# Last two states in token halves, inputs and side work re-sorted over four engines, stores by tile

## The chip, the cores and the metric

One Trainium2 chip; the program runs on all 8 cores at once, each with its own 512 tokens. The time is device microseconds of the slowest core.

## The reference

The input x is (2, 2048, 256) in f32. Two blocks follow, each with a residual. The first is a state space layer, the second a mixture of eight experts with top 2 and a shared expert:

```python
xc = silu(conv4(layernorm(x)) + conv_b)              # causal, per channel
delta = softplus(xc @ Wd.T + bd); Bm = xc @ Wb.T; Cm = xc @ Wc.T   # 16 states
h = exp(-exp(log_a) * dt) * h + dt * x_t * b_t       # per token, channel, state
y = sum over states of h * c_t
x = x + (y * sigmoid(layernorm(x) @ Wg.T + bg)) @ Wo.T + bo
s = sigmoid(xn @ gate_w.T); sel = top2(s + expert_bias)     # xn = layernorm(x)
out = x + sum over sel of down_e(relu(up_e(s * xn))**2) + shared_down(relu(shared_up(xn))**2)
```

The expert products are in bf16.

## The kernel before

Each core owns the last 512 tokens of a window of 2048; the 1536 ahead of them serve only to give the value of each state at the start of the own tokens. Tokens go in four chunks of 512; chunk 0 is "near", chunks 1 and 2 are "far", chunk 3 is "own". Channels lie on the 128 partitions in DH = 2 halves, N = 16 states.

The work is a list of 64 units. Units 0 to 15 are near states, 16 to 47 far ones (two per state, one for each half of the channels), 48 to 63 own ones. Each unit is 128 x 1024 in f32 and needs two operands: a decay, exp(-A * sum of delta), which ScalarE makes (`decay`, L883 and L887), and an input u * B. The input comes in one of three ways, set by `PE_INPUT` and `DVE_INPUT`, and GpSimd for what is left: GpSimd (L670, L673) or VectorE (L1116, L1119) multiply u by a row of B that a DMA has spread over the partitions into one of two buffers `Bb` (L571); or TensorE multiplies the turned u (`uT`) by a diagonal of B (L1432), which GpSimd (L623) or, for states in `DIAG_ACT`, ScalarE (L863) makes. One operand is in PSUM, the other in the SBUF ring of 5. Near and far units are reduced on VectorE (L1127, L1130) to one value per channel; own units are scanned over the tokens (L1145). The scanned state goes to one of three buffers `hb`, is weighed by the row of C, on GpSimd for the states in `POOL_C` (L682), else on VectorE (L1160) with C spread by TensorE (L1458), into one of `P_RING` buffers, and TensorE sums the states in PSUM with the identity (L1467). Before, the last state alone is scanned and weighed in two halves of 256 tokens.

All other work (normalising, turning, convolution, projections, B and C) are steps, put by hand in the table `STEPS` between the units of each engine: an engine runs the steps of unit q, then the unit. "z" is the delta projection (L1360, L1362), "br" the projection to rows of B and C, stored to memory by SP (L556), "bt" and "ut" the turned B and u, "R" the running sum of delta, "soft" the softplus, "part" and "rest" the split of C into three bf16 parts, "fill" matmuls without use (L1474). Results of steps share banks 0 and 1. Each engine runs its list strictly in order, so a step that waits holds all behind it.

The tail: gate (L1201), output projection (L1512 bias, L1519), residual (L1206), statistics, normalising and turn in two token halves, the scores (L1537), shared expert up (L1547) and down (L1554), expert up (L1564), relu on ScalarE (L925), square (L1273), expert down (L1576), and the weighted sums on VectorE (L1280, L1286), then two stores by SP (L606). `shared_down((0, 1))` stands inside the loop of experts, after expert 2.

## Time and profile before

| what | us |
|---|---|
| median of 3 runs | 240.55 (238.61 to 245.15) |
| the profiled execution's own time | 240.17 |
| its span on core 6, the slowest | 238.4 |
| spans of the eight cores | 231.5 to 238.4 |
| busy: TensorE / VectorE / ScalarE / GpSimd | 203.0 / 188.4 / 151.4 / 109.6 |

The span runs from the first to the last instruction of one core. A busy TensorE is not TensorE at its peak: records of matmuls are pipelined and their ends are modelled; f32 products show as two records each, transposes as one. DMA issues are not counted as busy.

### The profile page before, as it was taken

What the parts mean: (1) busy time and instruction counts of PE and PEld (TensorE: products, weight loads), DVE (VectorE), ACT (ScalarE), POOL (GpSimd) and SP (SyncE); (2) the same over time, 40 slices, a digit from 0 to 9 for tenths busy, and PEclk for the clock granted to TensorE, in tenths of its full rate; (3) what the DMA queues carried; (4) which work ended last, traced back from release to release, by engine and by line L of the source; (5) the groups of instructions that cost most, each with busy time, mean ns of one, the idle gap of its engine ahead of it and who ended that gap; (6) DMA issues with size and microseconds to landing.
All of it is one profiled execution on the core that took longest, in us unless ns stands there. A gap on an engine that the chain in (4) does not pass through costs nothing.

```text
span 238.4 us, 3376 instructions; the slowest of 8 cores (231.5 to 238.4 us)
## 1 busy us (share of the span) xinstructions
PE 203.0 (85%) x1096; PEld 140.2 (59%) x1096; DVE 188.4 (79%) x360; ACT 151.4 (63%) x232; POOL 109.6 (46%) x75
## 2 busy tenths in 40 slices
PE   8689274899899799949998898899768989999993
PEld 3242132367566583337797887698547865557672
DVE  3885669548987995898959889999999956648794
ACT  2486558596997699884999996842453005773550
POOL 1103200849922157709989937997993200000000
PEclk9999859599999999997999999999999999999999
DMA  4900243059899179453346450232040000000002
GB/s 140 299 12 0 73 70 88 14 81 143 120 125 150 21 137 291 88 98 88 92 99 125 186 129 8 80 96 37 7 44 3 0 0 0 0 4 1 0 3 88
DMA packets 8545, 18.11 MB, mean 76 GB/s; under 512 B 1104, under 2 KB 3664, under 8 KB 8400
## 3 DMA queue, kind: packets, MB, share of 16 engines
q1 hardware_dynamic: 6944, 14.47, 25.1%
q0 software_dynamic: 1152, 3.15, 9.4%
q10 hardware_dynamic: 432, 0.29, 0.4%
q8 instruction: 9, 0.15, 0.2%
q14 instruction: 8, 0.07, 0.1%
HBM read 20.26 MB, written 0.79 MB: 88 GB/s over the span
## 4 chain that ended last, share of the span: by engine, by line
PE 50%; DVE 15%; issue 11%; ACT 10%; DMA 6%; POOL 6%; ACTq 0%; DVEq 0%; POOLq 0%; SPq 0%
PE banks L1432 15%; DVE xin L1145 6%; PE banks L1352 5%; PE banks L1362 5%; PE banks L1467 4%; PE banks L1564 4%; PE banks L1576 4%; POOL ring L670 2%; PE banks L1310 2%; DMA Bb<-bc_far 2%; DMA small_s<-small 2%; PE banks L1554 2%; PE banks L1547 2%; DMA Bb<-bc_own 2%; ACT banks L887 2%
## 5 line engine op out<-in xcount | busy, mean ns | idle before, releaser
L1432 PEld LDWEIGHTS banks<-diag,uT 128*128 128x128 f32 x496 | 59.1, 196 | 11.9 <-issue 10.5
L1432 PE MATMUL banks<-diag,uT 128*128 128x128 f32 x496 | 60.8, 281 | 6.2 <-DVE ring L1130 5.5
L1130 DVE SCALAR_TENSOR_TENSOR ring<-banks,ring 128x1024 f32<-128x1024 f32 x32 | 38.0, 1221 | 9.0 <-ACT ring L883 3.6
L670 POOL TENSOR_TENSOR ring<-u,Bb 128x1024 f32<-128x1024 f32 x12 | 28.2, 2372 | 15.8 <-DMA Bb<-bc_far 14.4
L1467 PE MATMUL banks<-xn,ident 128*128 128x256 f32 x128 | 30.3, 383 | 2.8 <-POOL xn L682 1.7
L1467 PEld LDWEIGHTS banks<-xn,ident 128*128 128x128 f32 x128 | 23.9, 190 | 7.8 <-POOL xn L682 3.1
L887 ACT ACTIVATE banks<-delta_own,negA 128x512 f32<-128x512 f32 x20 | 13.0, 682 | 20.7 <-DVE xin L1145 20.7
L1127 DVE SCALAR_TENSOR_TENSOR ring<-banks,ring 128x512 f32<-128x512 f32 x32 | 20.5, 685 | 6.2 <-PE banks L1432 3.7
L623 POOL TENSOR_SCALAR_AFFINE_SELECT diag<-BT 128x512 f32<-128x512 f32 (+1 forms) x17 | 14.9, 881 | 20.4 <-ACT BT L797 15.6
L673 POOL TENSOR_TENSOR ring<-u_own,Bb 128x1024 f32<-128x1024 f32 x10 | 23.5, 2368 | 0.3 <-issue 0.3
L1145 DVE TENSOR_TENSOR_SCAN xin<-banks,h_first,ring 128x512 f32<-128x512 f32 (+1 forms) x20 | 23.3, 1210 | 0.0
L637 POOL TENSOR_TENSOR u<-delta,xc 128x512 f32<-128x512 f32 x6 | 9.6, 1600 | 22.5 <-DVE delta L1003 22.5
L682 POOL TENSOR_TENSOR xn<-xin,xc 128x1024 f32<-128x1024 f32 x6 | 14.1, 2355 | 10.2 <-PE banks L1467 5.1
L883 ACT ACTIVATE banks<-R,negA 128x1024 f32<-128x1024 f32 x16 | 17.3, 1107 | 2.2 <-DVE ring L1130 2.2
L925 ACT ACTIVATE xc<-banks 128x1024 bf16<-128x1024 f32 (+1 forms) x16 | 12.1, 806 | 9.6 <-PE banks L1564 8.4
L1362 PE MATMUL banks<-xc,wf 128*128 128x512 f32 x32 | 17.7, 679 | 0.0
L883 ACT ACTIVATE ring<-R,negA 128x1024 f32<-128x1024 f32 x16 | 17.5, 1138 | 0.0
L1352 PE MATMUL banks<-xpT,gate 128*128 128x512 f32 x24 | 13.2, 701 | 2.4 <-ACT xpT L748 2.4
L1145 DVE TENSOR_TENSOR_SCAN xin<-ring,h_first,banks 128x512 f32<-128x512 f32 x12 | 14.6, 1261 | 0.0
L1280 DVE SCALAR_TENSOR_TENSOR u<-banks,share,u 128x256 f32<-128x256 f32 x28 | 12.1, 477 | 2.0 <-PE banks L1576 1.4
L1160 DVE TENSOR_TENSOR xn<-xin,banks 128x1024 f32<-128x1024 f32 (+1 forms) x11 | 12.1, 1104 | 0.4
L1474 PE MATMUL banks<-still 128*128 128x512 bf16 x40 | 11.1, 422 | 1.1 <-DVE still L940 1.1
(153 smaller groups left out, 337.4 us busy)
## 6 DMA issues: line engine op xcount, KB each, us to landing
Bb<-bc_far SPq DMA_DIRECT2D x8, 512.0 KB, 5.2
wuT<-w_up POOLq DMA_DIRECT2D x4, 384.0 KB, 8.8
wdT<-w_down POOLq DMA_DIRECT2D x4, 384.0 KB, 10.3
xc<-bc_own SPq DMA_DIRECT2D x6, 256.0 KB, 7.1
Bb<-bc_own SPq DMA_DIRECT2D x3, 512.0 KB, 4.0
xpT<-w_tail SPq DMA_DIRECT2D x1, 1032.0 KB, 9.5
xin<-x SPq DMA_DIRECT2D x2, 512.0 KB, 8.3
Bb<-bc_near SPq DMA_DIRECT2D x2, 512.0 KB, 4.8
```

Of the source, the lines that this page charges most:

```text
L623: g.affine_select(out=dst, in_=values, compare_op=ALU.is_equal, fill=0.0, base=0, pattern=[[0, count], [-1, P]], channel_multiplier=1).the ...
L670: g.tensor_tensor(sum_in_sbuf(q), u[:, h, a:b], row, ALU.mult).then_inc(input_pool, 1)
L673: g.tensor_tensor(both(sum_in_sbuf(q)), src, row.unsqueeze(1).broadcast_to([P, DH, CH]), ALU.mult).then_inc(input_pool, 1)
L883: last = s.activation(dst, R[:, h, a:b], ACT.Exp, scale=negA[:, h, n:n + 1])
L887: last = s.activation(both(dst)[:, i], src, ACT.Exp, scale=negA[:, i, n:n + 1])
L1127: last = v.scalar_tensor_tensor(out=both(drop)[:, i], in0=both(keep)[:, i], scalar=1.0, in1=both(drop)[:, i], op0=ALU.mult, op1=ALU.mult, ...
L1130: last = v.scalar_tensor_tensor(out=drop, in0=keep, scalar=1.0, in1=drop, op0=ALU.mult, op1=ALU.mult, accum_out=acc[:, 1, h, n:n + 1])
L1145: last = v.tensor_tensor_scan(hb[:, n % H_RING, h, part], both(dec)[:, h, part], both(inp)[:, h, part], first, ALU.mult, ALU.add)
L1352: last = t.matmul(result("conv", c, h), conv_diag[:, h * TAPS + k, :], src, start=(k == 0), stop=(k == TAPS - 1))
L1362: last = t.matmul(result("z", c, o), WdT[:, h, o * P:(o + 1) * P], xc[:, c, h], start=False, stop=(h == DH - 1))
L1432: last = t.matmul(sum_in_psum(q)[:, col:col + P], uT[:, a // P + k, i * P:(i + 1) * P], diag[:, d % DIAGS, k * P:(k + 1) * P], start=True, ...
L1467: last = t.matmul(yacc[:, i, h], ident[:], weighed(n)[:, h, i * CH // 2:(i + 1) * CH // 2], start=(n == 0 and h == 0), stop=False, skip_gr ...
```

## The change

`HALVED` = 2: states 14 and 15 are both scanned and weighed in token halves; the first half's gate, projection and residual stand between the second half's scans on VectorE, and TensorE projects half one before it sums half two. `POOL_C` names eight states for GpSimd, not six, and `P_RING` is 3. Ten own inputs are made on TensorE, six of them from copies of uT scaled by ScalarE (`DIAG_ACT`), which TensorE only has to transpose. Near inputs: TensorE 4 (9 before), VectorE 6 (3), GpSimd 6 (4). Far: VectorE 1 state (2), GpSimd 7 (6); all far diagonals on GpSimd. The steps stand in another order, with 51 fills; the expert weights are loaded once at the start and three times late. The shared expert runs in token halves, its down product for tiles 0 and 1 ahead of the routing, and each of the four output tiles has a store of its own, two from SP and two from ScalarE's queue.

```diff
-H_RING, P_RING = 3, 2
-PE_INPUT = {'near': (3, 4, 5, 6, 9, 10, 12, 13, 14), 'far': (0, 5, 7, 9, 10, 12, 13, 15), 'own': (1, 2, 3, 6, 8, 14)}
-DVE_INPUT = {'near': (0, 1, 15), 'far': (3, 4), 'own': ()}
-DIAG_ACT = {'near': (10, 13), 'far': (0,), 'own': (2, 3, 6)}
+H_RING, P_RING = 3, 3
+PE_INPUT = {'near': (8, 10, 13, 15), 'far': (0, 5, 7, 9, 10, 12, 13, 15), 'own': (1, 2, 3, 4, 6, 7, 10, 11, 12, 13)}
+DVE_INPUT = {'near': (0, 1, 2, 3, 5, 14), 'far': (4,), 'own': ()}
+DIAG_ACT = {'near': (10,), 'far': (), 'own': (2, 4, 10, 11, 12, 13)}
...
-POOL_C = (0, 2, 4, 7, 10, 13)
+POOL_C = (0, 1, 4, 6, 8, 9, 11, 13)
...
-LAST_FILL = (2, 0, 0)
-CHAIN_FILL = {"gated": 0, "xn2": 6, "second": 2}
+TURN_FILL = (0, 0, 0, 0)
+LAST_FILL = (0, 0, 0)
+CHAIN_FILL = {"gated": 0, "xn2": 0}
...
+HALVED = 2
...
-        0: [("turn", 0, 0), ("fill", 0, 0), ("bias", 0, 0), ("head", 1, 0), ("fill", 0, 4), ("conv", 0, 1), ("turn", 1, 0),
-            ("z", 0, 0), ("z", 0, 1)],
-        1: [("br", 0, 0), ("turn", 2, 0), ("conv", 1, 1)],
-        2: [("bt", 0, 0), ("ut", 0, 0), ("z", 1, 0)],
-        3: [("conv", 2, 1)],
-        6: [("z", 1, 1)],
-        9: [("br", 1, 0), ("ut", 1, 0)],
-        11: [("bt", 1, 0), ("z", 2, 0)],
+        0: [("bias", 0, 0), ("turn", 0, 0)],
+        1: [("head", 1, 0), ("fill", 0, 4), ("conv", 0, 1)],
+        2: [("fill", 0, 10), ("z", 0, 0), ("turn", 1, 0), ("z", 0, 1), ("fill", 0, 4), ("br", 0, 0), ("bt", 0, 0),
+            ("fill", 0, 4), ("turn", 2, 0)],
+        3: [("conv", 1, 1)],
+        4: [("ut", 0, 0)],
+        5: [("z", 1, 0), ("fill", 0, 5), ("conv", 2, 1)],
+        7: [("z", 1, 1), ("br", 1, 0)],
+        9: [("fill", 0, 7), ("ut", 1, 0)],
+        11: [("bt", 1, 0)],
+        12: [("z", 2, 0)],
         13: [("z", 2, 1)],
-        14: [("br", 2, 0), ("bt", 2, 0), ("ut", 2, 0)],
-        15: [("turn", 3, 0)],
-        21: [("conv", 3, 0)],
...
     "act": {
-        0: [("std", 0, 0), ("std", 1, 0), ("norm", 0, 0), ("std", 2, 0), ("turn", 0, 0), ("decays", 0, 0), ("bias", 0, 0),
-            ("silu", 0, 0), ("silu", 0, 1), ("std", 3, 0), ("turn", 1, 0), ("soft", 0, 0), ("soft", 0, 1), ("norm", 2, 0)],
-        1: [("norm", 2, 1), ("turn", 2, 0), ("silu", 1, 0)],
-        2: [("silu", 1, 1), ("silu", 2, 0), ("bt", 0, 0)],
+        0: [("std", 0, 0), ("decays", 0, 0), ("std", 1, 0), ("norm", 0, 0), ("turn", 0, 0), ("bias", 0, 0), ("std", 2, 0),
+            ("silu", 0, 0), ("silu", 0, 1), ("soft", 0, 0), ("turn", 1, 0), ("soft", 0, 1), ("std", 3, 0), ("norm", 2, 0)],
+        1: [("norm", 2, 1), ("turn", 2, 0)],
+        2: [("silu", 1, 0), ("silu", 1, 1), ("silu", 2, 0)],
         3: [("soft", 1, 0)],
-        4: [("silu", 2, 1)],
-        7: [("soft", 1, 1)],
-        9: [("std", 4, 0), ("br", 1, 0)],
+        4: [("std", 4, 0)],
+        5: [("silu", 2, 1)],
+        6: [("soft", 1, 1)],
         10: [("ut", 1, 0)],
...
+        0: [("stats", 0, 0), ("shift", 0, 0), ("stats", 1, 0), ("bias", 0, 0), ("shift", 1, 0), ("norm", 0, 1), ("norm", 1, 0),
+            ("head", 1, 0), ("stats", 2, 0), ("shift", 2, 0), ("conv", 0, 0), ("norm", 1, 1), ("delta", 0, 0), ("stats", 3, 0),
+            ("R", 0, 0), ("delta", 0, 1), ("shift", 3, 0), ("br", 0, 0), ("R", 0, 1), ("const", 0, 0), ("stats", 4, 0),
+            ("conv", 1, 0)],
+        1: [("conv", 2, 0), ("bt", 0, 0), ("ut", 0, 0)],
+        2: [("delta", 1, 0)],
+        3: [("R", 1, 0)],
+        5: [("delta", 1, 1)],
+        6: [("br", 1, 0)],
+        9: [("shift", 4, 0), ("R", 1, 1), ("bt", 1, 0)],
+        12: [("delta", 2, 0), ("delta", 2, 1), ("halo", 3, 0), ("R", 2, 0)],
+        13: [("R", 2, 1), ("bt", 2, 0), ("norm", 3, 0), ("u", 2, 1)],
         30: [("delta", 3, 0), ("delta", 3, 1)],
...
     "pool": {
-        1: [("u", 0, 0), ("u", 0, 1)],
-        4: [("experts", 0, 0), ("u", 1, 0)],
-        5: [("experts", 0, 1)],
-        9: [("experts", 0, 2)],
-        11: [("u", 1, 1)],
-        16: [("experts", 0, 3), ("u", 2, 0)],
-        18: [("u", 2, 1)],
-        35: [("u", 3, 0), ("u", 3, 1), ("rest", 3, 0)],
-        47: [("rest", 3, 1)],
+        0: [("experts", 0, 0), ("u", 0, 0)],
+        3: [("u", 0, 1)],
+        8: [("u", 1, 0)],
+        9: [("u", 1, 1)],
+        13: [("u", 2, 0)],
+        34: [("u", 3, 0)],
+        40: [("u", 3, 1)],
+        41: [("experts", 0, 1)],
+        43: [("rest", 3, 0)],
+        48: [("experts", 0, 2)],
+        49: [("rest", 3, 1), ("experts", 0, 3)],
...
+        sums = [("shared", 0), ("shared", 1)] + [(i, k) for i in range(E - 1) for k in range(KT)]
...
-            return (slice(0, CH),) if n < N - 1 else (slice(0, CH // 2), slice(CH // 2, CH))
-        assert N - 1 not in POOL_C
+            return (slice(0, CH),) if n < N - HALVED else (slice(0, CH // 2), slice(CH // 2, CH))
...
-            for j in range(2):
-                sp.wait_ge(summed, sums_after(E - 1, 2 * j + 1))
-                sp.dma_start(out.rearrange("(k p) d -> p k d", p=P)[:, 2 * j:2 * j + 2, :], fin[:, 2 * j:2 * j + 2, :]).then_inc(half_stored, 16)
+            for k in (0, 2):
+                sp.wait_ge(summed, sums_after(E - 1, k))
+                sp.dma_start(out[k * P:(k + 1) * P, :], fin[:, k, :]).then_inc(tile_stored, 16)
...
+                if part != "far":
+                    act.wait_ge(ut_copied[last_chunk(first_unit(group))], 1)
                 for k in range((b - a) // P):
-                    last = s.activation(diag[:, d % DIAGS, k * P:(k + 1) * P], ident[:], ACT.Copy, scale=BT[:, a // P + k, n:n + 1])
+                    if part == "far":
+                        last = s.activation(diag[:, d % DIAGS, k * P:(k + 1) * P], ident[:], ACT.Copy, scale=BT[:, a // P + k, n:n + 1])
+                    else:
+                        last = s.activation(diag[:, d % DIAGS, k * D:(k + 1) * D], uT[:, a // P + k, :], ACT.Copy, scale=BT[:, a // P + k, n:n + 1])
...
-                if n < N - 1:
+                if n < N - HALVED:
                     scan(n)
                     if n >= WEIGH_LAG:
                         weigh(n - WEIGH_LAG)
-            for n in range(N - 1 - WEIGH_LAG, N - 1):
-                weigh(n)
-            for part in token_parts(N - 1):
-                scan(N - 1, part)
-                weigh(N - 1, part)
...
+            first, second = token_parts(N - 1)
+            for n in range(N - HALVED, N):
+                scan(n, first)
+            for n in range(N - HALVED - WEIGH_LAG, N - HALVED):
+                weigh(n)
+            for n in range(N - HALVED, N):
+                weigh(n, first)
+            scan(N - 2, second)
+            gate_states(0)
+            scan(N - 1, second)
+            weigh(N - 2, second)
             residual(0)
             statistics2(0)
+            weigh(N - 1, second)
+            make_shift2(0)
+            gate_states(1)
             residual(1)
-            make_shift2(0)
             statistics2(1)
             make_shift2(1)
             dve.wait_ge(shift2_made, 2)
...
+                        if (part, n) in act_groups and part != "far":
+                            last = transpose(sum_in_psum(q)[:, col:col + P], diag[:, d % DIAGS, k * D + i * P:k * D + (i + 1) * P], ident[:])
+                        else:
+                            last = t.matmul(sum_in_psum(q)[:, col:col + P], uT[:, a // P + k, i * P:(i + 1) * P],
+                                            diag[:, d % DIAGS, k * P:(k + 1) * P], start=True, stop=True, skip_group_check=True)
...
-                        fill(banks[:, 7], i)
+                        place_free(pe, *jobs[k + 1])
+                        fill(banks[:, place(*jobs[k + 1])[0]], i)
...
+            for n in range(N - HALVED, N):
+                sum_state(n, (0,))
+            fill(banks[:, 1], CHAIN_FILL["gated"], start=False)
+            project_out(0)
+            for n in range(N - HALVED, N):
+                sum_state(n, (1,))
...
+            turn_xn2(0)
+            project_out(1)
...
+            expert_up(0, first)
+            for j in range(HM):
+                shared_up(j, 0, first)
+            turn_xn2(1)
+            score(0)
+            pe.wait_ge(sh_squared, HM)
+            pe.wait_ge(xn2_copied_v, 1)
+            shared_down((0, 1))
             score(1)
...
+            expert_up(0, second)
+            for j in range(HM):
+                shared_up(j, 1, second)
             for e in range(E - 1):
                 expert_up(e + 1)
-                if e < 2:
-                    pe.wait_ge(sh_relu, e + 1 if e == 0 else HM)
+                if e == 0:
+                    pe.wait_ge(sh_relu, HM + 1)
+                    pe.wait_ge(score_exp, 1)
+                if e == 1:
+                    pe.wait_ge(sh_relu, 2 * HM)
                 expert_down(e)
-                if e == SHARED_AT:
-                    pe.wait_ge(sh_squared, HM)
-                    shared_down((0, 1))
```

## Rows read from the trace of the kernel before

**Rows 1.** Busy us by stage, all engines, granted clock, DMA share, GB/s

```profile
core 6: us, PE busy (x) PEld busy (x) DVE busy (x) ACT busy (x) POOL busy (x), PEclk, DMA share, GB/s
...
31.90:86.80 54.90, 47.65 (x253) 31.72 (x254) 44.10 (x102) 43.40 (x75) 24.70 (x24) 0.91 0.56 90
86.80:141.70 54.90, 48.72 (x296) 36.63 (x296) 44.84 (x74) 48.95 (x56) 43.49 (x25) 0.97 0.54 133
141.70:191.90 50.20, 42.90 (x235) 35.07 (x233) 49.77 (x47) 21.82 (x39) 36.09 (x17) 1.00 0.18 35
191.90:238.40 46.50, 42.16 (x246) 28.20 (x246) 30.60 (x83) 19.53 (x32) 0.00 (x0) 1.00 0.04 12
```

**Rows 2.** Chain that ended last: start us, us, what; front

```profile
43.16 3.71 PE banks L1362 x4
...
56.79 1.93 PE banks L1362 x4
```

**Rows 3.** Busy us by stage, one stretch of the front

```profile
42.50:51.00 8.50, 8.44 (x14) 3.47 (x15) 4.50 (x10) 5.76 (x8) 6.85 (x7) 0.66 0.12 30
```

**Rows 4.** Groups by line: busy us, mean ns, idle before; ScalarE's main table load

```profile
L721 ACT ACT_TABLE_LOAD x6 | 7.7, 1283 | 2.3 <-issue 2.2
```

**Rows 5.** Time line: start us, us, engine, line; TensorE, VectorE, GpSimd

```profile
10.22 1.03 PE L1474 MATMUL banks<-still 128*128 128x512 bf16 x4
...
34.71 2.35 DVE L1119 TENSOR_TENSOR ring<-u,Bb 128x1024 f32<-128x1024 f32 x2
...
63.01 2.36 POOL L673 TENSOR_TENSOR ring<-u,Bb 128x1024 f32<-128x1024 f32 x1
...
63.07 2.32 DVE L958 SCALAR_TENSOR_TENSOR shift<-mv,rstd 128x4 f32<-128x4 f32 x1
...
99.17 2.00 DVE L1116 TENSOR_TENSOR ring<-u,Bb 128x1024 f32<-128x1024 f32 x1
```

**Rows 6.** Time line of ScalarE, end of the near states

```profile
79.25 0.68 ACT L774 ACTIVATE bcT<-banks,small_s 32x512 f32<-32x512 f32 x1 [1.49 <-PE banks L1371]
...
81.92 2.44 ACT L863 ACTIVATE diag<-ident,BT 128x128 f32<-128x128 f32 x8
```

**Rows 7.** Time line of GpSimd: expert load, first far inputs, state 6

```profile
68.89 0.59 POOL L632 DMA_DIRECT2D wuT<-w_up  x1
...
86.22 4.71 POOL L670 TENSOR_TENSOR ring<-u,Bb 128x1024 f32<-128x1024 f32 x2 [7.61 <-DMA Bb<-bc_far]
...
106.84 4.69 POOL L670 TENSOR_TENSOR ring<-u,Bb 128x1024 f32<-128x1024 f32 x2 [6.75 <-DMA Bb<-bc_far]
```

**Rows 8.** Busy us by stage, GpSimd's full stretch of the far states

```profile
106.80:139.40 32.60, 30.59 (x229) 27.11 (x228) 27.37 (x48) 28.14 (x30) 31.59 (x19) 0.95 0.47 124
```

**Rows 9.** Time line of VectorE, own states: scans, weighing, halved state

```profile
144.29 4.81 DVE L1145 TENSOR_TENSOR_SCAN xin<-ring,h_first,banks 128x512 f32<-128x512 f32 x4
149.02 1.20 DVE L1160 TENSOR_TENSOR xn<-xin,banks 128x1024 f32<-128x1024 f32 x1
...
187.59 1.39 DVE L1145 TENSOR_TENSOR_SCAN xin<-banks,h_first,ring 128x256 f32<-128x256 f32 x2
189.11 0.69 DVE L1160 TENSOR_TENSOR xn<-xin,banks 128x512 f32<-128x512 f32 x1
```

**Rows 10.** Chain that ended last: transposes, sum of a state, plain input

```profile
40.17 1.08 PE banks L1310 x8
...
149.11 1.74 PE banks L1467 x8
...
155.89 1.78 PE banks L1432 x16
```

**Rows 11.** Chain that ended last: the tail's projections and shared expert

```profile
193.66 3.66 PE banks L1519 x16
...
204.46 5.15 PE banks L1547 x12
...
217.71 2.59 PE banks L1554 x12
```

**Rows 12.** DMA issues: xcount, KB each, median us to landing

```profile
wdT<-w_down POOLq DMA_DIRECT2D x4, 384.0 KB, 10.3
...
out<-u SPq DMA_DIRECT2D x2, 256.0 KB, 2.5
```

More of the change, by code:

```diff
@@ L899, in _, with inverse_std2 @@
                 decay(q)
-            for j in range(2):
+            def inverse_std2(j):
                 two = slice(2 * j, 2 * j + 2)
@@ L1141, in scan @@
                 else:
[L1142 removed]
+                    dve.wait_ge(half_scanned, n - (N - HALVED) + 1)
                 for h in range(DH):
@@ L1310, in transpose, with fill @@
                 return t.matmul(o, i, one, start=True, stop=True, is_transpose=True, skip_group_check=True)
+            def fill(bank, count, start=True):
+                for _ in range(count):
+                    t.matmul(bank, still[:], still[:, 0:1].broadcast_to([P, bank.shape[1]]), start=start, stop=start, skip_group_check=True)
             def turn(c):
@@ L1469, in sum_state @@
                     last.then_inc(y_summed, 1)
-            def fill(bank, count, start=True):
-                for _ in range(count):
-                    t.matmul(bank, still[:], still[:, 0:1].broadcast_to([P, CH]), start=start, stop=start, skip_group_check=True)
             pe.wait_ge(still_made, 1)
```

199 lines of the change are left out of this document (95 added, 104 removed).

## The prediction

> **What bounds the kernel now.** I read the busy times by stage first: after a start of 31.9 us come near states, far states, own states and tail [rows 1]. VectorE works 49.8 of 50.2 us in the own states, so that stretch is its list of operations. In the tail VectorE is busy 30.6 of 46.5 us and TensorE 42.2: a chain. In near and far nobody is full; VectorE has 10.8 and 10.1 us free. Next I read the chain that ended last, front and tail [rows 2, 11], then the time lines of the engines it passes through.
>
> The front chain shows TensorE at low clock: four f32 records of a projection took 3.71 us at 43 us and 1.93 us at 57 us [rows 2]; the granted clock around the first was 0.66 [rows 3]. ScalarE loads the exp and log table six times, at 1.283 us, and loads another before the silu steps between them [rows 4]. The far states hang on the last near step, the copy of the B rows of chunk 2, over at 79.94 us: 6.3 us later GpSimd starts its first far input, having waited 7.61 us for a row [rows 6, 7]. From 106.8 to 139.4 GpSimd is busy 31.6 of 32.6 us, ScalarE 28.1, VectorE 27.4 [rows 8]: near the end of the far states three engines are close to full.
>
> **The near states.** Five near inputs leave TensorE, 8.9 us at 1.78 for 16 records [rows 10]. The order has 51 fills against 4; 39 of the new ones stand ahead of the far states and, at 0.26 us [rows 5], take 10.1 us back. They are put where TensorE waits; without that cover they cost their 10.1 us. The silu steps are grouped, so one pair of table loads goes here: 2.6 us of ScalarE [rows 4]. VectorE gets three more near inputs at 1.22 us, a u product (0.7, a little over half an input), two BT copies (0.3 each, by their size a quarter) and one copy of B rows (0.7, as ScalarE's [rows 6]), and loses a uT copy of 1.2, as wide as an input: together +4.4 us. Its busy time becomes 48.5 of 54.9 [rows 1, 5].
>
> Walking the new order: unit 0 is reduced at 38 to 39 us (about 37 before), since the turn of chunk 2 ends 1 us later. Then TensorE waits about 6 us: the projection of chunk 1 needs bank 0, which the uT copy frees, and VectorE comes to that copy after two inputs, a reduction and a convolution. So the projection starts near 43.5 us as before, warm (1.93 us) or cold (3.71) [rows 2]; both ends stay open. From there ScalarE has a table pair less and VectorE no longer waits for TensorE's inputs of units 3 to 6. I get the row copy of chunk 2 over at 74.9 us (warm) or 76.6 (cold) instead of 79.94. GpSimd's first far input moves by the same 3.3 to 5.0 us. Inside this walk I allow 2 us of waits between VectorE and GpSimd.
>
> **The far states.** State 3 moves to GpSimd: two units, 4.71 us. They fall into the 6.75 us in which it waited for the row of state 6 [rows 7], for that load is sent when state 3 is consumed: 14.9 us after GpSimd's first far input before (99.17 + 2.00 [rows 5]), 15.2 now. VectorE loses two inputs (2.4 us). The diagonals of state 0 leave ScalarE, where they lay on the chain for 2.44 us [rows 6], and go to an idle GpSimd. One split of C (1.15 us, about half an input) moves behind the first own input, and two loads of expert weights, each two issues of 0.59 [rows 7], in ahead of it. GpSimd's pass from first far to first own input, 53.2 us before (86.2 to 139.4), becomes 53.2 + 2.4 - 1.2 = 54.4, ending near 136.4 with the middle of 3.3 and 5.0. ScalarE keeps 49 us of work [rows 1] and starts it about 4 us earlier, 2.4 of that the diagonals: it allows 137 to 138. I take the first own scan at 137.4 instead of 141.9: -4.5, bounds 0 and -6.5. Eight rows of C (six before) and an expert load, 10.3 us to land [rows 12], share the queues with the row of own state 0, which is why I stay off the early end.
>
> **The own states.** VectorE's list before, to the end of its last weighing: 15 states at 2.36 us (four scans in 4.81, less overlap), nine weighings at 1.11, 4.25 for the halved state (scans 1.39 and weighing 0.7 each half), 0.2 of first values: 50.0 us [rows 9]. After: 14 x 2.36 + 6 x 1.11 + 4 x 1.36 + 4 x 0.63 + 0.2 = 47.9, and inside it gate 0.65, residual 0.65, statistics 1.0 of the first half: 50.2 us. So the same length, with part of the tail's work inside.
> GpSimd has five own inputs left and eight weighings as wide as an input, 31 of 50 us; each weighing ends before the scan three states on needs its buffer, and the third buffer removes waits for TensorE's sums.
> TensorE makes ten inputs. A plain one costs 1.78 us; from scaled copies it is eight transposes, 1.08 us; a state's sum costs 1.74 [rows 10]. States 10 to 13 take 1.08 + 1.74 + 0.1 = 2.9 us each against VectorE's 2.9: level. Hidden, but a late sum costs up to 0.7 us.
> ScalarE makes four scaled copies of 128x256 for such a state. No row shows one; the nearest are 128x128 ones, eight in 2.44 us [rows 6]: four cost 1.2 us if width is free and 2.4 if it doubles them. I take 2.2. With them states 1, 3, 11 and 12 get their decays just in time. I book 0.7 us of stalls, bounds 0 and 3.
>
> In the Trainium skill, TensorE: Matmul & The Clock Gate, Part 4: PE-mode transpose, a 128x128 transpose measured about 275 ns inside a kernel. By it eight would be 2.2 us, more than the plain 1.78, and the scaled copies a loss; the trace has eight in 1.08 [rows 10], which the sum goes by.
>
> **The tail.** Before: 43.6 us from the last weighing (191.9) to the last sum (235.5). After it, by the new order: half sum 0.9, gate 0.7, the second half's projection (half of 3.66 and its bias, 2.2), behind one turn; residual, statistics, shift, normalising, turn and copy as before. Meanwhile TensorE runs the first halves of expert 0 and the shared expert (3.4 us) and shared down 0 and 1 (2.6). The second half's score ends 63.1 us after the first own scan, 61.9 before. Behind it stand 0.7 + 2.6 us instead of 0.7 + 5.15, and the loop of experts lacks the 2.59 of shared down [rows 11]. Expert loop from 66.4, last sum at 89.6, against 93.6: -4.0 us. VectorE's two early shared sums (0.8) end before the score returns. Bounds -1.5 (TensorE held behind the shared down, whose squares come from ScalarE) and -6.
> The stores of 128 KB replace 256 KB ones of 2.5 us [rows 12], and the last leaves alone: -0.3, bounds 0 and -0.7.
>
> **The sum**, against the profiled execution's own 240.17 us (span 238.4 and 1.8 around it; the median of the three runs is 240.55): -4.5 + 0.7 - 4.0 - 0.3 = -8.1, so 232.1; I say 232.
>
> **Rivals.**
> A. The front gives nothing: bank 0, TensorE cold after its wait, and ScalarE and GpSimd hold the first own scan at 141.9. For it: those two are nearly full [rows 8]; against it: the free VectorE in both stretches [rows 1]. 240.2 + 0.7 - 4.3 = 236.6. Chance 0.20.
> B. The halved end gives nothing: sums, gate and projections wait in line for each other on TensorE. Against it: TensorE has gaps there. 240.2 - 4.5 + 0.7 - 0.3 = 236.1. Chance 0.10.
> C. Slower: VectorE and GpSimd shut each other out. A tiny shift took 2.32 us at 63.07, while GpSimd ran an input from 63.01 to 65.37; an input beside GpSimd's diagonals took 2.00 instead of 1.22 [rows 5]. The near states now have inputs 2, 3, 5, 14 and a u product on VectorE among GpSimd's six inputs. If each waits a whole one: 5 x 2.37 = 11.9, of which 2 are booked: 232.1 + 9.9 = 242.0. It turns slower than before above 10.1 us of waits. Against it: before unit 4 GpSimd has no input to make. Chance 0.07. The Trainium skill, SBUF — State Buffer, Who interferes with whom, says that a VectorE operation with two SBUF inputs and a GpSimd one that reads SBUF exclude each other, the first to start keeping the port to its end. The two rows agree, and the rule speaks against inputs on VectorE there.
> D. The scaled copies lose: at the low clock, 1.9 times as slow [rows 2], eight transposes take 2.1 us, so a state of 10 to 13 takes 4.0 with its sum at full clock, 1.1 over VectorE: 4.4 more, 236.5. Against it: the granted clock was 1.00 in the own states [rows 1]. Chance 0.05; the page's 275 ns would give about the same time.
>
> **Chances.** The forecast has 0.58, own range 228 to 236. The range for 8 in 10 takes in A, B and D: 226.5 to 239.5. Over 2% faster is under 235.7, over 2% slower above 245.4; this is about what a measurement of this kernel tells from no change. Faster: nearly all of the forecast, a third of A, B and D: 0.67. Slower 0.05, within 2% 0.28.
>
> **What would show it.** Right: first own scan at about 137.4; GpSimd's first far input at 81 to 83 us; own states near 50 us with VectorE full; the expert loop without shared down inside. Wrong: near inputs on VectorE well over 1.3 us (C); a granted clock under 0.8 after 40 us and a first own scan after 140 (A); TensorE idle from the first half's gate to the second half's turn, and the same 43.6 us from last weighing to last sum (B); VectorE idle in own states 10 to 13, released by TensorE or ScalarE (D).

## The result and the profile after

The changed kernel takes 247.96 us in the median of 6 runs (243.55 to 257.68), the kernel before 240.28 beside it; the ratio is 1.020, 95% interval 1.013 to 1.027. I had forecast 232.0 (8 in 10: 226.5 to 239.5), and faster. The profiled execution took 246.21 us; the kernel before had 240.17 in its own. In some executions of every kernel here the cores of one die run at a lower clock and the time is longer: the medians contain such executions, the ratios leave them out.

Spans of the cores of the changed kernel:

```profile
core 3: 244.5 us, clock 0.944
...
core 5: 230.4 us, clock 0.977
```

They reach from 230.4 to 244.5 us, 14.1 apart (10.9 in another execution); those of the kernel before stood within 6 us of each other on the mean of its runs. The program's time is the slowest core's, so the first question is what sets core 3 apart. Its busy time by stage (near, the gap ahead of the first own scan, own states, tail), to be laid beside [rows 1]:

```profile
core 3: us, PE busy (x) PEld busy (x) DVE busy (x) ACT busy (x) POOL busy (x), PEclk, DMA share, GB/s
33.00:90.40 57.40, 42.01 (x177) 21.71 (x176) 47.17 (x97) 36.91 (x57) 25.12 (x15) 0.88 0.19 62
...
141.10:150.20 9.10, 2.07 (x18) 1.85 (x16) 0.00 (x0) 3.08 (x6) 2.42 (x2) 0.75 0.94 130
150.20:202.90 52.70, 45.58 (x240) 38.77 (x240) 49.76 (x53) 25.65 (x49) 34.34 (x19) 0.91 0.16 37
202.90:244.50 41.60, 38.20 (x238) 28.06 (x238) 28.39 (x76) 19.72 (x36) 0.00 (x0) 1.00 0.04 14
```

The tail is shorter by what was forecast (last weighing to last sum 39.4 us, 43.6 before). The line of 9.10 us is new: VectorE does nothing in it and the DMA engines are 0.94 busy. The time lines of SyncE's queue, of GpSimd and of VectorE around it (start, length, engine, line):

```profile
122.52 4.45 SPq L580 DMA_DIRECT2D xc<-bc_own  x6
127.02 1.27 SPq L580 DMA_DIRECT2D more_c<-bc_own  x2
128.39 22.11 SPq L573 DMA_DIRECT2D Bb<-bc_own  x3
```

```profile
128.01 0.59 POOL L634 DMA_DIRECT2D wuT<-w_up  x1
128.60 0.54 POOL L635 DMA_DIRECT2D wdT<-w_down  x1
...
147.78 2.34 POOL L675 TENSOR_TENSOR ring<-u_own,Bb 128x1024 f32<-128x1024 f32 x1 [10.06 <-issue]
150.08 1.15 POOL L648 TENSOR_TENSOR spl<-spl 32x512 f32<-32x512 f32 x1
```

```profile
140.87 0.19 DVE L1200 TENSOR_TENSOR h_first<-banks,acc 128x32 f32<-128x32 f32 x1
150.25 2.46 DVE L1164 TENSOR_TENSOR_SCAN xin<-banks,h_first,ring 128x512 f32<-128x512 f32 x2 [9.18 <-POOL ring L675]
...
159.04 2.45 DVE L1164 TENSOR_TENSOR_SCAN xin<-ring,h_first,banks 128x512 f32<-128x512 f32 x2 [1.65 <-issue]
```

Eight C rows go out from 122.5 to 128.3, an expert load (two transfers of 384 KB) starts at 128.01, the row of own state 0 at 128.39. GpSimd issues a second load at 136.6, is free at 137.7 and starts the own input at 147.78: it had to wait for that row, and VectorE, ready at 141.06, waited 9.18 us for it. The releaser shown is only "issue", so the cause is read from the landings. The DMA issues of the same core, first over the whole execution (the rows of 256 KB are those of own states 0 and 5), beside [rows 12], then those from 128.35 to 129 us alone:

```profile
more_c<-bc_own SPq DMA_DIRECT2D x2, 256.0 KB, 14.3
Bb<-bc_own SPq DMA_DIRECT2D x2, 256.0 KB, 17.2
```

```profile
wuT<-w_up POOLq DMA_DIRECT2D x1, 384.0 KB, 13.1
wdT<-w_down POOLq DMA_DIRECT2D x1, 384.0 KB, 17.4
Bb<-bc_own SPq DMA_DIRECT2D x1, 256.0 KB, 19.3
```

Before, own rows of 256 KB landed in 4.6 us (median of four on core 6). Here the row of own state 0 took 19.3 us: 128.39 + 19.3 = 147.7, the moment GpSimd starts. On the eight cores the wait of VectorE ahead of the first own scan was 5.3, 6.0, 2.2, 9.2, 7.0, 2.0, 9.9 and 4.9 us; before it was none on every core. The second idle, 1.65 us at 159, follows from the same row by way of TensorE:

```profile
141.22 1.95 PE L1467 MATMUL banks<-diag,uT 128*128 128x128 f32 x16
152.85 1.94 PE L1335 MATMUL banks<-ident,diag 128*128 128x128 f32 x8 [9.69 <-DVE xin L1164]
...
155.20 3.75 PE L1467 MATMUL banks<-diag,uT 128*128 128x128 f32 x16
```

TensorE stood idle for 9.69 us, until VectorE's late first scans were done, and came back at half clock (granted 0.50 from 146 to 158 us). The 16 records of state 3's input took 3.75 us, not the 1.95 of those at 141.22, and ended at 158.95; VectorE's scan of state 3 starts at 159.04.

So the profiled core adds up: VectorE ready at 141.1 (141.9 before), -0.8; wait +9.2; own states 52.6 instead of 50.0, +2.6; tail 39.4 instead of 43.6, -4.2; end behind the last sum 2.3 instead of 2.9, -0.6. Together +6.2 on 240.17: 246.4, measured 246.21.

Two things are left: is the expert load the cause, and where did the 4.5 us of the front go?

### The profile page after: what moved, and what is told of

Same layout as the page of the kernel before. It is cut to its first block, busy times and chain, and to the rows that moved or that the text cites. A ratio compares the mean times of both kernels' runs of the same rounds, so it can differ in the third digit from the quotient of the medians.

```text
span 244.5 us, 3337 instructions; the slowest of 8 cores (230.4 to 244.5 us)
## 1 busy us (share of the span) xinstructions
PE 203.6 (83%) x1071; PEld 138.1 (56%) x1071; DVE 188.3 (77%) x365; ACT 152.2 (62%) x234; POOL 112.6 (46%) x74
## 4 chain that ended last, share of the span: by engine, by line
PE 37%; issue 17%; DVE 16%; DMA 10%; ACT 10%; POOL 7%; SPq 2%; DVEq 0%; POOLq 0%; ACTq 0%
PE banks L1394 5%; PE banks L1601 4%; PE banks L1504 4%; PE banks L1613 4%; DMA Bb<-bc_far 4%; DVE xin L1164 3%; DMA Bb<-bc_own 3%; PE banks L1403 3%; PE banks L1335 3%; POOL ring L672 3%; POOL ring L675 2%; PE banks L1591 2%; SPq L580 2%; PE banks L1584 2%; ACT banks L894 2%
## 5 line engine op out<-in xcount | busy, mean ns | idle before, releaser
L1467 PEld LDWEIGHTS banks<-diag,uT 128*128 128x128 f32 x368 | 44.3, 198 | 7.0 <-issue 6.4
L1467 PE MATMUL banks<-diag,uT 128*128 128x128 f32 x368 | 45.6, 283 | 1.8 <-DVE ring L1149 1.8
L672 POOL TENSOR_TENSOR ring<-u,Bb 128x1024 f32<-128x1024 f32 x14 | 32.9, 2372 | 6.0 <-DMA Bb<-bc_far 6.0
L675 POOL TENSOR_TENSOR ring<-u,Bb 128x1024 f32<-128x1024 f32 x6 | 15.2, 2538 | 22.9 <-DMA Bb<-bc_near 22.9
L1164 DVE TENSOR_TENSOR_SCAN xin<-ring,h_first,banks 128x512 f32<-128x512 f32 x20 | 24.1, 1262 | 1.7 <-issue 1.7
L1504 PE MATMUL banks<-xn,ident 128*128 128x256 f32 x88 | 21.1, 382 | 1.5 <-DVE xn L1179 1.5
L1340 PE MATMUL banks<-still 128*128 128x512 bf16 x77 | 21.1, 419 | 1.4 <-DVE still L959 1.1
L1164 DVE TENSOR_TENSOR_SCAN xin<-banks,h_first,ring 128x512 f32<-128x512 f32 (+1 forms) x12 | 12.5, 1090 | 9.2 <-POOL ring L675 9.2
L1394 PE MATMUL banks<-xc,wf 128*128 128x512 f32 x32 | 19.3, 734 | 0.0
L675 POOL TENSOR_TENSOR ring<-u_own,Bb 128x1024 f32<-128x1024 f32 x6 | 14.1, 2358 | 10.1 <-issue 10.1
L625 POOL TENSOR_SCALAR_AFFINE_SELECT diag<-BT 128x1024 f32<-128x1024 f32 (+1 forms) x15 | 15.1, 1016 | 6.2 <-issue 5.2
L894 ACT ACTIVATE banks<-R,negA 128x512 f32<-128x512 f32 x24 | 15.5, 678 | 2.5 <-DVE R L1034 1.3
```

The source lines that it names most:

```text
L672: g.tensor_tensor(sum_in_sbuf(q), u[:, h, a:b], row, ALU.mult).then_inc(input_pool, 1)
L675: g.tensor_tensor(both(sum_in_sbuf(q)), src, row.unsqueeze(1).broadcast_to([P, DH, CH]), ALU.mult).then_inc(input_pool, 1)
L894: last = s.activation(both(dst)[:, i], src, ACT.Exp, scale=negA[:, i, n:n + 1])
L1164: last = v.tensor_tensor_scan(hb[:, n % H_RING, h, part], both(dec)[:, h, part], both(inp)[:, h, part], first, ALU.mult, ALU.add)
L1340: t.matmul(bank, still[:], still[:, 0:1].broadcast_to([P, bank.shape[1]]), start=start, stop=start, skip_group_check=True)
L1394: last = t.matmul(result("z", c, o), WdT[:, h, o * P:(o + 1) * P], xc[:, c, h], start=False, stop=(h == DH - 1))
```

## The experiments

Times are the medians of each kernel, with its ratio to the kernel before on the same chip. "Ready" is when VectorE has its first values for the own states, mean over the eight cores: 139.2 us before (135.2 to 141.9), 137.2 in the changed kernel (134.3 to 141.1).

### 1. Expert loads late

```diff
-        41: [("experts", 0, 1)],
         43: [("rest", 3, 0)],
-        48: [("experts", 0, 2)],
-        49: [("rest", 3, 1), ("experts", 0, 3)],
+        49: [("rest", 3, 1)],
+        50: [("experts", 0, 1)],
+        52: [("experts", 0, 2)],
+        54: [("experts", 0, 3)],
```

> The changed kernel with the last three loads of expert weights moved behind the first own input (units 50, 52 and 54 of GpSimd's list), nothing else. Theory 1, the weight loads of units 41 and 48 take the DMA queues from the row of own state 0: the wait of VectorE before the first own scan (2.2 to 9.9 us on seven of the cores, 0 on core 5) goes to under 1 us on all, and the kernel runs in 237 to 241 us. Theory 2, the eight C rows ahead of that row in SP's queue are what delays it: the wait stays at 5 us or more, 246 us.

Measured: 236.41 us, ratio 0.973 (0.962 to 0.984). Nothing but the place of three loads differs from the changed kernel, and 11.5 us are gone by the medians, 4.7% by the ratios (1.020 to 0.973). The first expert load now follows the first own input everywhere, and the wait ahead of the first scan is 0 on cores 0 to 3, 0.7 on core 7, and 2.1, 3.1 and 2.1 on the others; own states 50.9 us where nothing waits, tail 39.4. The time comes out just under theory 1's range, but its "under 1 us on all" does not hold: on three cores the row is late with no expert load beside it (and the changed kernel's wait on core 5 was 2.0, not the 0 in the expectation). The rows of core 0:

```profile
xc<-bc_own SPq DMA_DIRECT2D x6, 256.0 KB, 6.3
...
more_c<-bc_own SPq DMA_DIRECT2D x2, 256.0 KB, 7.9
Bb<-bc_own SPq DMA_DIRECT2D x2, 256.0 KB, 5.9
```

5.9 us in the median of two where core 3 of the changed kernel had 17.2. The row of own state 0 alone landed in 7.2 us on core 3, not 19.3. "Ready" is at 139.0 on the mean (136.5 to 143.5): the front gives nothing in this execution.

### 2. Expert loads early

```diff
-        3: [("u", 0, 1)],
+        3: [("u", 0, 1), ("experts", 0, 1), ("experts", 0, 2), ("experts", 0, 3)],
```

and none at units 41, 48, 49.

> The changed kernel with the last three loads of expert weights moved to GpSimd's idle stretch at 26 us (behind its second u product). Theory 1: no wait before the first own scan, but the near rows of B (issued from 27 us on) now share the queues; GpSimd idles there anyway, only VectorE's first two near inputs at 34 us can be late, by up to 5 us. 237 to 244 us. Theory 2: the wait before the first own scan stays, 246 us or more.

Measured: 242.69 us, ratio 1.007 (1.002 to 1.012). No core waits for its own row by more than 0.6 us, own states 50.9, but "ready" is at 146 on the mean (143.6 to 149.0). Against experiment 1 that is 6.3 us: early loads share the queues with the first rows of the near states, which land in 9.9 us on core 0 (512 KB rows) instead of 3.5, and "ready" is 7 us later.

### 3. The own row ahead of the C rows

```diff
                     if stored == NCH:
-                        for i in range(len(POOL_C)):
-                            load_c(i)
                 load_row(g)
+                if part == "own" and loads[g - 1][0] != "own":
+                    for i in range(len(POOL_C)):
+                        load_c(i)
```

> The changed kernel with the row of own state 0 sent ahead of the eight C rows in SP's queue, weight loads where the change put them. Theory 1: the row is sent 6 us earlier relative to the C rows, so it can still meet the weight load of unit 41 but no longer all eight C rows; the wait falls by half at most, 241 to 246 us. Theory 2: the wait is gone, 237 to 241 us.

Measured: 243.92 us, ratio 1.012 (1.002 to 1.023). The wait ahead of the first own scan is gone on every core, and the own states take 55.9 to 61.0 us. Waits of core 1 in the own states, and landings of core 3:

```profile
POOL ring L675 <- issue: 12.6, 1, 12.6
...
DVE xin L1164 <- issue: 9.4, 1, 9.4
```

```profile
xc<-bc_own SPq DMA_DIRECT2D x6, 256.0 KB, 13.6
...
more_c<-bc_own SPq DMA_DIRECT2D x2, 256.0 KB, 21.8
```

The row itself lands in 3.5 to 6.3 us; the C rows behind it are what comes late. With the loads in place the delay does not go away, the order only picks who has it. The second theory's wait came, its time did not.

### 4. The kernel before with the late load places

The kernel before with its three early loads moved to units 41, 48 and 49, six C rows as it has them.

> The kernel before with only its expert weight loads moved to where the change has them (one at the start, then units 41, 48 and 49); it keeps six C rows. Theory 1: GpSimd's first own input, which had 2.5 us to spare, comes late, and the first own scan with it; 243 to 247 us. Theory 2: no wait, and near states freed from the weight loads at 46 to 70 us: 238 to 241 us.

Measured: 240.84 us, ratio 0.998 (0.993 to 1.002), no wait. On core 3 the row of own state 0 is issued at 124.68 and the load starts at 125.60, 0.9 us behind it; the row lands in 7.7 us (4.3 before), which its slack covers. Theory 2 gave the time, though the near states gained nothing (row copy of chunk 2 at 79.8 on the mean, 79.4 before). So a load at that unit is not harmful by itself. The traces show how the C rows and the loads add up. Landing of the row of own state 0, mean over the eight cores and range:

| kernel | C rows ahead | expert load starts | landing, us | wait of VectorE, us |
|---|---|---|---|---|
| before | 6 | none there | 5.1 (4.2 to 6.4) | 0 |
| experiment 4 | 6 | 0.9 us behind the row | 6.5 (5.1 to 7.7) | 0 |
| experiment 1 | 8 | after the first own input | 9.6 (6.9 to 12.5) | 0 to 3.1 |
| the changed kernel | 8 | 2.4 us ahead to 1.2 us behind | 16.1 (12.4 to 19.3) | 2.0 to 9.9 |

The loads add 1.4 us behind six rows and 6.5 us behind eight. Core 2 of the changed kernel, the one where the load started behind the row (1.2 us), still took 13.7 us, so the order of the two is not what matters most. One difference stays mixed in: with six rows the own row goes out 1.5 to 3.4 us behind the last C row, with eight 0.1 us behind.

### 5. The old front with the new end

Side work, near and far inputs and expert loads of the kernel before; own states, weighing, halved tail and stores of the changed one.

```diff
-PE_INPUT = {'near': (8, 10, 13, 15), ...
-DVE_INPUT = {'near': (0, 1, 2, 3, 5, 14), 'far': (4,), 'own': ()}
+PE_INPUT = {'near': (3, 4, 5, 6, 9, 10, 12, 13, 14), ...
+DVE_INPUT = {'near': (0, 1, 15), 'far': (3, 4), 'own': ()}
```

> The front of the kernel before (its order of side work, its near and far inputs, its expert loads) with the own states, the weighing, the halved tail and the stores of the changed one. If the front gives nothing on the mean and the own row waits for nothing, VectorE is ready for the first own scan at about 139.2 us on the mean, as before, the own states take 50.9 us, T to the last sum 90.2 us, as in the run with the late expert loads: about 237 us, some 3.4 below before. If the new front is worth the 4.5 us of the prediction, this kernel is 4 us slower than the one with the late expert loads. With the own row waiting all the same (first own scan 5 us or more after VectorE is ready): 242 us.

Measured: 236.63 us (235.89 to 237.20), ratio 0.985 (0.976 to 0.994). "Ready" at 139.5, own states 50.9 and tail 39.3 on all eight cores, first scan to last sum 90.2 against 93.6. This is the first case of the expectation. The second half of the change is worth 3.6 us by itself.

### 6. BT first on VectorE

```diff
-        9: [("shift", 4, 0), ("R", 1, 1), ("bt", 1, 0)],
+        9: [("bt", 1, 0), ("shift", 4, 0), ("R", 1, 1)],
```

The edit sits on the kernel of experiment 1. It answers what core 3 of the changed kernel shows in the near states. VectorE there, then GpSimd, then TensorE:

```profile
64.88 1.56 DVE L977 SCALAR_TENSOR_TENSOR shift<-mv,rstd 128x4 f32<-128x4 f32 x1
66.36 3.44 DVE L1034 TENSOR_TENSOR_SCAN R<-one,R,delta 128x512 f32<-128x512 f32 x1
69.73 0.26 DVE L1054 COPY BT<-banks 128x128 f32<-128x128 f32 x1
```

```profile
64.04 4.68 POOL L675 TENSOR_TENSOR ring<-u,Bb 128x1024 f32<-128x1024 f32 x2
```

```profile
70.04 0.39 PE L1392 MATMUL banks<-half_b,bT 64*128 64x512 bf16 x1 [3.62 <-DVE BT L1054]
70.36 3.63 PE L1394 MATMUL banks<-xc,wf 128*128 128x512 f32 x4
```

The shift, 1.56 us instead of 0.31, ends where the first of GpSimd's two inputs does (66.4); the scan of R ends 1.1 us behind the second (68.7) and took 3.44 us, where one of that size takes 1.28 elsewhere. The Trainium skill, SBUF — State Buffer, Who interferes with whom, states that a VectorE operation with two SBUF inputs and a GpSimd one that reads SBUF exclude each other. The trace agrees. BT comes late, TensorE idles 3.6 us and its next projection takes 3.63 instead of 1.98 (granted clock 0.64 from 70 to 72 us and 0.51 from 72 to 74). Core 5 of the same execution came to that scan earlier: 1.72 us, idle 0.65, projection 1.98, and its far states start 6.4 us before core 3's.

> The changed kernel with late expert loads, and on VectorE at unit 9 the copy of BT ahead of the shift and the second half of R. If the front loses its gain because that copy comes late (behind a scan that GpSimd's inputs hold up) and TensorE then stands idle and comes back cold, the row copy of chunk 2 ends 1.5 to 5 us earlier on the cores where it was late (79 to 81.5 us), and the time falls by 1 to 3 us against the late expert loads alone (236.4). If the copy of BT is not what delays the row, the row copies and the time stay within 1 us.

Measured: 240.79 us over four runs (lowest 236.33), too few for a ratio; the row copy of chunk 2 ends at 79.7 us on the mean (76.9 to 81.7), with the old order 79.0 (76.9 to 84.2). The mean did not move, which is the second case of the expectation. The trace of core 3 says why (VectorE, then TensorE):

```profile
67.57 0.29 DVE L1055 COPY BT<-banks 128x128 f32<-128x128 f32 x1 [2.55 <-PE banks L1336]
67.78 1.34 DVE L978 SCALAR_TENSOR_TENSOR shift<-mv,rstd 128x4 f32<-128x4 f32 x1
69.05 3.45 DVE L1035 TENSOR_TENSOR_SCAN R<-one,R,delta 128x512 f32<-128x512 f32 x1
```

```profile
68.23 1.98 PE L1395 MATMUL banks<-xc,wf 128*128 128x512 f32 x4
...
75.07 2.54 PE L1468 MATMUL banks<-diag,uT 128*128 128x128 f32 x16 [2.62 <-DVE ring L1147]
```

On all eight cores the projection now follows the copy after 0.4 us and takes 1.98 us, as hoped. But the shift and the scan of R moved with it: on seven cores one of the two runs beside GpSimd's inputs and takes 3.4 to 3.7 us (in the changed kernel that was so on cores 1 and 3 alone), VectorE's reductions come late, and TensorE waits for them further on, here 2.62 us. The cores show what this stall costs. Core 4 escaped it (scan 1.27 us) and has its row copy at 76.9 us, the seven others at 79.0 to 81.7. In the changed kernel it is the same: 78.9 and 81.5 on cores 1 and 3, 74.9 to 77.7 on the six others. On core 3, with the same stall in both kernels, the row copy stands at 81.7 us without the slow projection and at 81.5 with it. So the late copy and the slow projection are at most a small part of what is lost; the stall goes with a late row on every core. That is read from the cores of two executions, as no edit removes the stall alone.

### 7. UT ahead of the convolution

```diff
-        1: [("conv", 2, 0), ("bt", 0, 0), ("ut", 0, 0)],
+        1: [("bt", 0, 0), ("ut", 0, 0), ("conv", 2, 0)],
```

> The changed kernel with late expert loads, and on VectorE at unit 1 the copies of BT and UT ahead of the convolution of chunk 2. If TensorE's idle 5.1 us before the far product of chunk 1 (41.9 us) and its 1.2 GHz behind it matter, that product starts 3 us earlier and takes 1.9 us, not 3.8, and the row copy of chunk 2 ends 1 to 3 us earlier. If the near states are bound by VectorE and GpSimd there, nothing moves by more than 1 us at the end, and the later convolution may cost 1 us.

Measured: 242.64 us over four runs (lowest 240.13), "ready" at 142.4 on the mean. Core 0, TensorE:

```profile
41.19 1.98 PE L1395 MATMUL banks<-xc,wf 128*128 128x512 f32 x4
...
54.95 0.60 PE L1393 MATMUL banks<-half_b,bT 64*128 64x512 bf16 x1 [7.25 <-ACT xc L757]
55.48 3.78 PE L1395 MATMUL banks<-xc,wf 128*128 128x512 f32 x4
```

The projection came earlier and warm, as expected; then ScalarE's silu waited for the convolution now behind the copies, the next one behind it in ScalarE's order released TensorE 7.25 us late, and TensorE came back at half clock. Granted clock from 48 to 60 us: 0.59, against 0.89 in experiment 1. The row copy of chunk 2 ends 3.7 us later on the mean (82.6 against 79.0). A stall removed at one place appeared larger at the next.

### 8. Scaled copies undone

ScalarE makes plain diagonals of 128x128 for TensorE's own inputs; edit on the kernel of experiment 1.

```diff
-                    if part == "far":
+                    if True:
...
-                        if (part, n) in act_groups and part != "far":
+                        if False:
```

> The changed kernel with late expert loads, with ScalarE making plain diagonals of 128 x 128 for TensorE's own inputs, no copies scaled by UT: the rival that the scaled copies lose predicts that this is faster by 0.5 to 2 us (own states shorter). The prediction's price (TensorE's product on a scaled copy no longer than a plain one, ScalarE's copy of 128 x 256 cheap) says it is the same or slower by up to 2 us; own states 50.9 us with the copies.

Measured: 241.87 us, ratio 1.001 (0.995 to 1.006). Own states 52.8 us on the six cores where the own row was in time, 50.9 with the copies: they are worth 1.9 us. On two cores the row was late again (scan after a wait of 3.2 and 4.4 us, own states 55.4), and those were the slowest; that part of the 5 us is not the copies'.

### 9. The second half of u first

The row copy of chunk 2 ended 2.4 us earlier in experiment 1's core 0 than in core 0 before, and yet TensorE's first far product started at 84.37 against 84.38. It waited for uT, and that for u on VectorE.

```diff
-        13: [("R", 2, 1), ("bt", 2, 0), ("norm", 3, 0), ("u", 2, 1)],
+        13: [("u", 2, 1), ("R", 2, 1), ("bt", 2, 0), ("norm", 3, 0)],
```

> The changed kernel with late expert loads, and on VectorE at unit 13 the second half of u of chunk 2 ahead of the second half of R, the copy of BT and the normalising. Theory: the row copy of chunk 2 ends 2.4 us earlier than before, yet the first far product of TensorE begins at 84.4 us in both, because uT of chunk 2 comes late: u at 80.43 stands behind the normalising (1.50 us), the transposes follow at 81.25, ScalarE's copy at 82.36. With u first, the transposes end 0.5 us after those of BT and the next products, the far product begins about 1.5 us earlier, and the time falls by 1 to 1.5 us below the late expert loads alone (236.4, to about 235). Rival: the far states are bound by GpSimd's inputs and the row's landing, and nothing moves by more than 0.3 us.

The two versions, TensorE on core 0, experiment 1 and this one:

```profile
78.34 0.43 PE L1336 MATMUL banks<-ident,bcT 32*128 32x32 f32 x4
...
81.25 1.06 PE L1336 MATMUL banks<-ident,u 128*128 128x128 f32 x8 [0.51 <-DVE u L1028]
...
84.37 3.74 PE L1468 MATMUL banks<-diag,uT 128*128 128x128 f32 x32
```

```profile
77.55 0.43 PE L1336 MATMUL banks<-ident,bcT 32*128 32x32 f32 x4
...
79.80 1.04 PE L1336 MATMUL banks<-ident,u 128*128 128x128 f32 x8
...
82.88 3.74 PE L1468 MATMUL banks<-diag,uT 128*128 128x128 f32 x32
```

From BT's transposes to the product 5.3 us instead of 6.0: 0.7 gained, not 1.5. Measured: 236.70 us (lowest 234.07), ratio 0.982 (0.973 to 0.992). The profiled execution was 234.07, with "ready" at 136.1 on the mean (134.6 to 137.7), the earliest of all here. Experiment 11 has the same order of steps there and 138.6 (133.9 to 141.1): two executions of one front differ by more than the step. The step is shown in the trace, its worth in time is within the scatter.

### 10. Old near states, new order from unit 19 on

The near lists and side work up to unit 18, with the early loads, from the kernel before.

> Near states and their side work of the kernel before, with its expert loads early; the order of side work from unit 19 on, the far inputs, own states and tail of the changed one. Near as before: row copy of chunk 2 at 79.5 us, first far scan of the second kind at 86.3 us. If the far states themselves gained (50.5 us from there to VectorE's readiness in the run with late loads, 52.5 to 55 in the run with the old order), VectorE is ready at 137 us, not 139.5, and the time is 234.5, 2 below the run with the old order. If that gap only shifts with the near part, the time is that of the run with the old order, 236.6.

Measured: 238.79 us over seven runs (lowest 234.73), ratio 0.978 (0.969 to 0.988), which overlaps that of experiment 5. "Ready" at 139.3, where experiment 5 had 139.5: at this milestone the new order of the far states brings nothing without the near one.

### 11. Own row behind six C rows

Experiment 9 with the row of own state 0 issued between the sixth and the seventh C row.

> The kernel with late expert loads and u first, and the row of own state 0 issued behind six rows of C instead of eight. Where the own row waited (2 to 3 us on three cores of the run with late loads, with no weight load beside it), 512 KB fewer stand ahead of it: the wait falls below 1 us. The last two C rows then land behind it (first used by the seventh and eighth of GpSimd's weighings, some 30 us later), so the own states stay 50.9 us: equal to u first alone or up to 1.5 us faster. If the row's landing depends on all that is in flight and not on what was issued ahead, the wait stays 2 to 3 us.

Measured: 236.32 us (233.74 to 238.05), ratio 0.981 (0.966 to 0.994). No core waits for its own row by more than 0.1 us, own states 50.9 on all eight: with no load beside them the queue leaves room for two late C rows. The row lands in 8.9 us on the mean, as in experiment 9 (8.6); what it gains is that it goes out earlier. Equal to experiment 9 in time.

### 12. Expert loads in the far states

Experiment 9 with the loads at units 20, 25 and 30.

> The kernel with u first, and the three expert loads in the far states (units 20, 25, 30, about 90 to 112 us), all landed before the eight rows of C are issued at 117 us. If only what shares the queues with the C rows and the own row matters, the wait ahead of the first own scan is as with the loads at units 50 to 54 (0, or 2 us on two cores) and the time is 236.5 as there. If a load of 384 KB slows whatever rows are under way, GpSimd's far inputs wait for their rows instead (each of the eight lands in 5 us at present, and is asked for every 4 to 5 us), VectorE is ready for the own states 1 to 3 us later, and the time is 238 to 239.

Measured: 240.93 us over 12 runs, ratio 1.004 (1.000 to 1.008). The row copy of chunk 2 ends early (76.2 on the mean) and all of it is lost: "ready" at 142.3 on the mean (134.7 to 146.1). Waits of core 6 from 80 to 145 us:

```profile
DVE ring L1150 <- POOL ring L673: 13.5, 7, 4.2
POOL ring L673 <- DMA Bb<-bc_far: 10.3, 3, 4.3
```

The same lines of core 6 in experiment 9, from 80 to 135 us:

```profile
POOL ring L673 <- DMA Bb<-bc_far: 3.9, 2, 2.9
...
DVE ring L1150 <- POOL ring L673: 2.4, 3, 1.1
```

The far rows of core 0 land in 5.8 us instead of 3.8; on core 6 GpSimd waits 6.4 us more for them, and VectorE behind it. The second theory was right, its price too low.

## Why the prediction was wrong

**The step that failed** is the first own scan, "-4.5, bounds 0 and -6.5" in the far states. Measured on the slowest core: 150.2 us instead of 137.4, that is +8.3 against 141.9. Two things were in it.

First, the sum counts the two early expert loads with "two issues of 0.59" each on GpSimd. The load's cost is in the queues, not in the issue. I had named the neighbours ("Eight rows of C (six before) and an expert load, 10.3 us to land [rows 12], share the queues with the row of own state 0"; it was two loads by my own count) and used them only to stay off the early end: the bound on the late side stood at 0, though the row had 9.3 us (128.4 to GpSimd's 137.7 on core 3) and a load alone takes 10 to land. The row took 19.3 us, the wait was 2.0 to 9.9 us over the cores. Experiment 1 takes most of it back: 11.5 us. The two extra C rows, which the sum did not price either, are the rest: up to 3.1 us of wait with no load beside them. Behind the late scan the own states took 1.7 us more as well (52.6 instead of 50.9), 1.65 of it behind TensorE's half clock. As a rival this mechanism was missing; it would have been the one on the slower side, and more than C.

Second, the walk through the near states, "74.9 us (warm) or 76.6 (cold) instead of 79.94". The row copy of chunk 2 ended at 77.6 on the mean, 1.8 before the old kernel's 79.4, but from 74.9 to 81.5: only cores 5 and 7 made the forecast, and core 3 was 0.6 us later than the slowest one before. Over the six kernels with these near states (the changed one, experiments 1, 3, 8, 9 and 11; 9 and 11 with u earlier) the means are 77.3 to 79.1, the slowest cores average 82.0 against 80.9. For "ready" the mean is 1.2 us earlier than before and the slowest core 0.5 (141.4 against 141.9). What the traces show in the way of the step: the projection of chunk 1 behind the idle time was cold (3.78 on core 3, 3.37 on core 5, near the dear end of what was left open); the scan of R ran into GpSimd's inputs on cores 1 and 3, the two whose row copy came last (rival C's mechanism, 3.4 us with the shift on core 3, far under its 9.9 us); and the early row found TensorE waiting for uT (experiment 9). The spread from core to core was 3.8 us at the row copy before, and 3.2 to 8.0 in those six. How much of the front's loss each of the three makes stays open: experiment 7 made the first projection warm and lost more behind it, experiment 6 spread the second to seven cores, experiment 9 gained 0.7 us at the third.

**Rival A** (the front gives nothing, 236.6 us) is what remains when the load is moved: 236.41 in experiment 1, 236.63 with the old front in experiment 5. Its sign of a granted clock under 0.8 after 40 us showed on core 3 (0.50 from 44 to 46 us, 0.51 from 72 to 74). Its reason was wrong in part: ScalarE and GpSimd did not hold the scan by their work, a row did. It had a chance of 0.20, too little, since its condition "TensorE cold after its wait" was a branch of my own main case.

**The own states** were right where the rows were in time: 50.2 and 0.7 of stalls, measured 50.9 in experiments 1, 5, 9 and 11 (in the changed kernel itself 51.3 to 52.6, 52.6 on core 3 for the idle at 159). The list of the own states before adds up to 49.8, not the 50.0 that stands behind it; the trace has 50.0. ScalarE's four scaled copies of 128x256 took 1.70 us, where 2.2 was taken from bounds of 1.2 and 2.4. Rival D is refuted by experiment 8: without the copies 1.9 us longer. Eight transposes of diagonals took 1.04 us at full clock in the trace after, as in [rows 10]; the first eight behind the idle time took 1.94 us, at granted clock 0.50. The Trainium skill, TensorE: Matmul & The Clock Gate, Part 4: PE-mode transpose, has about 275 ns for one of 128x128 in bf16 inside a kernel; as the price of each of these f32 ones it would have made the copies a loss. The trace has 0.13 us for each of eight in a row, and the measurement decides.

**The tail** was right: first scan to last sum 90.2 us against 89.6 forecast and 93.6 before, and rival B is out. The chain of the changed kernel shows the second half's projection and the single loop of experts behind it:

```profile
205.30 1.92 PE banks L1547 x8
207.88 2.59 PE banks L1584 x12
...
230.78 1.37 PE banks L1613 x12
```

The projection of 3.66 us in [rows 11] is two of 1.9 now, and the first (198.59 us) lies inside the own states. **The stores** gave 0.6 us behind the last sum (2.9 on core 6 before, 2.3 on core 3 now), 0.3 forecast; bounds 0 and 0.7.

Own states, tail and stores together were forecast at -3.6 and measured at -3.6 (experiment 5, -1.4 to -5.8 by its ratio's interval). The front was forecast at -4.5 and gave -0.5 at "ready" on the slowest core (mean of the six), with +9.2 of a new wait and its followers behind it.

No version of the front shown here beats experiment 5 beyond the scatter. Experiments 1, 5, 9 and 11 all beat both kernels, at 236.3 to 236.7 us; 11 has the lowest median and no wait for the own row on any core.

## What to carry to other kernels

A prefetch that is moved costs time where it lands, not the 1.1 us of its issues: write down every transfer that is in flight with it, how much slack the most urgent has, and put the bound of the cost at the whole landing time. Moving the urgent transfer ahead moves the delay to the next (experiment 3), which helps only if the next has slack (the last two C rows of experiment 11). And where the time is the slowest core's, a re-sorting that helps on the mean counts only if the unlucky cores gain too; look at all cores' milestones, not at one.

## What the runs showed that I had not expected

Placing the same three loads (2.3 MB) at about 26 us, in the far states, at 128 us or behind the first own input gave 242.7, 240.9, 248.0 and 236.4 us (the second on the kernel of experiment 9, which has 236.7 with late loads): there was one stretch, the own states with the DMA engines at 0.18 [rows 1], that was no longer for them: 50.9 us wherever the row was in time, as without them (experiment 5).

The 256 KB row of own state 0 landed in 4.2 to 6.4 us before, in 6.9 to 12.5 us behind eight like it, and in 12.4 to 19.3 us with expert loads beside those.

After an idle time of 3.6 us on core 3 and 7.25 us in experiment 7 TensorE's projection of four f32 records took 3.63 and 3.78 us (the level of 1.2 GHz), after 0.65 us on core 5 it took 1.98 (2.4 GHz, granted clock 1.00). Against core 5, a late 0.26 us copy on VectorE cost TensorE 4.6 us on core 3; yet experiment 6 took those away and the row copy came no earlier.
